# Projections of a second attention layer issued during the first layer's tail, and expert slot tiles gathered by token number

## The diff under test

For the second layer, three groups of normalised tokens are staged in a buffer of their own during the last group of the first layer, and the fourth behind its residual. Projections, squares and windows of the four groups are interleaved with the tail of the first layer. ScalarE reads q, k and v straight from PSUM, GpSimd subtracts for q and VectorE for k. The window keys of the second layer are the first 32 in place of the last 32, and the shifts go out in two halves. Key rows of three groups are stored and loaded ahead of the fourth. In the routing, VectorE makes one-hot matrices of slot row and slot tile for each token tile, 16 matmuls sum them to a map from slot to token number, and GpSimd gathers each of the 24 slot tiles from token rows in DRAM, at most four in flight, before it scatters the results. The cleared slot rows, both scatters of before and the reload are gone.

```diff
-            store_parts(1)
-            load_k(1, 0)
...
+            for g in range(GROUPS - 1):
+                store_keys(1, g)
+                store_queries(1, g)
+            load_k(1, 0, 0, GROUPS - 1)
             load_q(GROUPS, 0, shifts=False)
-            store_shifts(1)
+            turn_half_shifts(0)
+            store_keys(1, GROUPS - 1)
+            store_half_shifts(0)
+            load_k(1, 0, GROUPS - 1)
+            load_q(GROUPS, 0, rows=False)
+            store_queries(1, GROUPS - 1)
+            turn_half_shifts(1)
+            load_q(GROUPS, 1)
+            store_half_shifts(1)
             sp.wait_ge(s_flag, 2)
...
-            sp.wait_ge(s_id0, 7)
-            for a in range(2):
-                sp.dma_start(xs_rows.rearrange("(j p) (a d) -> p j a d", p=P, a=2)[:, :, a, :],
-                             zeros[:, :].unsqueeze(1).to_broadcast([P, SLOT_TILES, D])).then_inc(s_moe_w, 16)
-            sp.wait_ge(s_rc, 9)
-            sp.dma_start(slot_rows.rearrange("(p j) o -> p (j o)", p=P), nobody[:, :]).then_inc(s_moe_w, 16)
             for G in range(GROUPS + 1, 2 * GROUPS):
                 load_q(G, 0)
                 load_q(G, 1)
...
+            for g in range(GROUPS):
+                sp.wait_ge(s_xg, 2 * GROUPS + g + 1)
+                sp.dma_start(token_rows.rearrange("(t p) c -> p t c", p=P)[:, g * TPG:(g + 1) * TPG, :],
+                             xy[:, g * TPG:(g + 1) * TPG, :, :].rearrange("p t a d -> p t (a d)")
+                             ).then_inc(s_rows, 16)
...
+            for i in range(2):
+                pool.wait_ge(s_mt[i], 16 * TILES // 2)
+            query_rest(0)
+            query_low(0)
+            query_rest(1)
             guess(3, EARLY, TILES)
+            query_low(1)
             guess(4, EARLY, TILES)
+            for g in range(2, GROUPS):
+                query_rest(g)
+                query_low(g)
...
-            pool.wait_ge(s_place, 2)
-            pool.wait_ge(s_moe_w, 32 * E + 48)
-            for t in range(TILES):
-                nc.gpsimd.indirect_dma_start(xs_rows, bass.IndirectOffsetOnAxis(place_i[:, t:t + 1], 0),
-                                             xy[:, t, :, :].rearrange("p a d -> p (a d)"), None).then_inc(s_scat, 16)
-            pool.wait_ge(s_place, 3)
-            for t in range(TILES):
-                nc.gpsimd.indirect_dma_start(slot_rows, bass.IndirectOffsetOnAxis(row_i[:, t:t + 1], 0),
-                                             token[:, t:t + 1], None).then_inc(s_ids, 16)
-            pool.wait_ge(s_slot, 16)
+            pool.wait_ge(s_rows, 16 * GROUPS)
+            pool.wait_ge(s_qk, 2 * LUNITS)
+            pool.wait_ge(s_index, 1)
+            for j in range(SLOT_TILES):
+                if j >= GATHERS:
+                    pool.wait_ge(s_gat[j % GATHERS], 16 * (j // GATHERS))
+                nc.gpsimd.indirect_dma_start(slots[:, j, :], None, token_rows,
+                                             bass.IndirectOffsetOnAxis(slot_source[:, j:j + 1], 0)
+                                             ).then_inc(s_gat[j % GATHERS], 16)
+            pool.wait_ge(s_index, 2)
...
+            def second_keys(g):
+                G = GROUPS + g
                 cols = slice(g * QG, (g + 1) * QG)
...
+                act.wait_ge(s_k_ps, G + 1)
+                if g >= 2:
+                    act.wait_ge(s_rest, 2 * GROUPS + g - 1)
+                    act.wait_ge(s_kn_ps, G - 1)
+                nc.scalar.activation(kf[g % 2], Sp[:, 1, :], ACT.Copy).then_inc(s_kf, 1)
+                nc.scalar.activation(Ks[:, 0, cols], Sp[:, 1, :], ACT.Copy).then_inc(s_round, 1)
+                nc.scalar.activation(sqk[g % 2], Sp[:, 1, :], ACT.Square).then_inc(s_sqk, 1)
+            def second_queries(g):
+                G = GROUPS + g
+                cols = slice(g * QG, (g + 1) * QG)
+                act.wait_ge(s_q_ps, G + 1)
+                if g >= 2:
+                    act.wait_ge(s_rest_q, g - 1)
+                nc.scalar.activation(qf[g % 2], Sp[:, 0, :], ACT.Copy, scale=SCALE).then_inc(s_qf, 1)
+                nc.scalar.activation(Qs[:, 0, cols], Sp[:, 0, :], ACT.Copy, scale=SCALE).then_inc(s_round, 1)
+                nc.scalar.activation(sqq[g % 2], Sp[:, 0, :], ACT.Square, scale=SCALE).then_inc(s_sqq, 1)
...
+            def second_middles(g):
+                cols = slice(g * QG, (g + 1) * QG)
+                act.wait_ge(s_rest, 2 * GROUPS + g + 1)
+                nc.scalar.activation(Ks[:, 1, cols], kr[g % 2], ACT.Copy).then_inc(s_round, 1)
+                act.wait_ge(s_rest_q, g + 1)
+                nc.scalar.activation(Qs[:, 1, cols], qr[g % 2], ACT.Copy).then_inc(s_round, 1)
...
+            second_tokens(0)
+            for g in range(GROUPS):
+                second_keys(g)
+                second_queries(g)
+                second_values(g)
+                if g < GROUPS - 2:
+                    second_tokens(g + 1)
+                second_middles(g)
+                if g == GROUPS - 2:
+                    second_tokens(g + 1)
+            act.wait_ge(s_qs, 2 * GROUPS)
...
+            def second_turn(g):
+                pe.wait_ge(s_xg, GROUPS + g + 1)
+                if g:
+                    pe.wait_ge(s_xT, GROUPS + g)
+                else:
+                    pe.wait_ge(s_exp, FIRST_EXP[1])
+                for tt in range(TPG):
+                    last = nc.tensor.transpose(X[:, 0, tt * P:(tt + 1) * P], staged[:, g * TPG + tt, :], ident[:, :])
+                last.then_inc(s_xt_ps, 1)
...
+            def second_windows(g):
+                pe.wait_ge(s_kbd, 3)
+                pe.wait_ge(s_round, 4 * (GROUPS + g) + 4)
+                for t in range(g * TPG, (g + 1) * TPG):
+                    if t >= 2:
+                        pe.wait_ge(s_win, TILES + t - 1)
+                    elif t == 1:
+                        pe.wait_ge(s_res, GROUPS)
+                    window_scores(1, t, Mi if t % 2 else Sp[:, 3, :])
+            def second_prologue():
+                G = GROUPS - 1
+                second_turn(0)
+                tail_outputs(G, 0)
+                second_keys(0)
+                second_queries(0)
+                tail_outputs(G, 1)
+                second_values(0)
+                tail_outputs(G, 2)
+                second_turn(1)
+                tail_outputs(G, 3)
+                tail_transpose(G)
+                second_norms(0)
+                tail_project(G)
+                second_keys(1)
+                second_queries(1)
+                second_values(1)
+                second_turn(2)
+                second_norms(1)
+                second_windows(0)
+                second_keys(2)
+                second_queries(2)
+                second_values(2)
+                second_norms(2)
+                second_windows(1)
+                second_turn(3)
+                second_keys(3)
+                second_windows(2)
+                second_queries(3)
+                second_values(3)
+                second_norms(3)
+                second_windows(3)
...
+            for t in range(TILES):
+                if t % (TILES // 2) == 0:
+                    pe.wait_ge(s_place, 2 + 2 * t // TILES)
+                last = mm(Sp[:, 2, 0:SLOT_TILES], in_row[:, t, :], in_tile[:, t, :], start=(t == 0),
+                          stop=(t == TILES - 1), skip_group_check=True)
+            last.then_inc(s_map, 1)
...
+            def half_shifts(u):
+                dve.wait_ge(s_win, TILES + (u + 1) * TILES // HALVES)
+                half = slice(u * TILES // HALVES, (u + 1) * TILES // HALVES)
+                link(v.tensor_scalar(ngm[:, half, :], mx[:, half, :], -1.0, -SHIFT[1], ALU.mult, ALU.add))
+                split(ngm[:, half, :].rearrange("p t h -> p (t h)"), ok[:, half, :].rearrange("p t h -> p (t h)"),
+                      half_parts[:, u, 0], half_parts[:, u, 1], half_parts[:, u, 2]).then_inc(s_ms, 1)
+            def second_prologue():
+                G = GROUPS - 1
+                copy_outputs(G, QUADS - 1)
+                for i in range(2):
+                    dve.wait_ge(s_mt[i], 16 * TILES // 2)
+                tail_normalise(G, 0)
+                tail_normalise(G, 1)
+                key_rest(0)
+                tail_normalise(G, 2)
+                tail_normalise(G, 3)
+                key_low(0)
+                tail_copy(G)
+                key_window(1, 0)
+                tail_residual(G)
+                dve.wait_ge(s_res, GROUPS)
+                statistics(x, EARLY)
+                moments(EARLY, TILES)
+                key_norms(1, 0)
+                inverse_deviations(3, EARLY, TILES, lambda: key_rest(1))
+                for t in range(EARLY, TILES):
+                    done = normalise(y[:, t, :], x, t)
+                link(done)
+                moments_of_normalised(EARLY, TILES)
+                inverse_deviations(4, EARLY, TILES, lambda: key_norms(1, 1))
+                stage(GROUPS - 1)
+                key_low(1)
```

(201 more changed lines are left out.)

434 lines of the change are left out of this document (196 added, 238 removed).

## What the kernel has to compute

```python
q = xq @ wq.T + bq                       # layer 1, per head of 8; k, v alike; S 2048, D 128, H 16
top = top_k(relu(q_idx @ k_idx.T), 64)   # over the first 1984 keys, for each token
x = x + softmax(q @ [k[top], k_last_64].T / sqrt(8)) @ [v[top], v_last_64] @ wo.T + bo
z = layernorm(x)                         # layer 2
z = z + attention(layernorm(z) * ln1_w + ln1_b, w_qkv) @ w_proj   # all 2048 keys
r = layernorm(z) * ln2_w + ln2_b
e = argmax(r @ gate_w + gate_b)          # one of 8 experts for each token
z = z + gelu(r @ w1[e]) @ w2[e]          # hidden width 512
return x + z
```

## The kernel as it stood

| what | us |
|---|---|
| time, median of 3 runs (range) | 1389.76 (1387.97 to 1390.29) |
| the profiled execution's time | 1392.31 |
| its span | 1390.6 |
| PE busy | 1188.4 |
| ACT busy | 1022.7 |
| DVE busy | 505.3 |
| POOL busy | 81.9 |

### One profiled run, no edit

One profiled execution on the slowest core, in us unless ns is written; L12 is line 12 of the kernel. 1 busy time (PEld: TensorE's weight loads), 2 busy tenths in 40 slices (PEclk: granted clock), 3 DMA queues, 4 the chain that ended last, 5 costly groups with the idle time before them and its releaser, 6 DMA issues.

```text
span 1390.6 us, 27573 instructions
## 1 busy us (share of the span) xinstructions
PE 1188.4 (85%) x11383; PEld 330.9 (24%) x11384; DVE 505.3 (36%) x2077; ACT 1022.7 (74%) x968; POOL 81.9 (6%) x94
## 2 busy tenths in 40 slices
PE   4842699999999999999967499999999999998257
PEld 2310122222222222222224111121112112211157
DVE  5899288517860687020027400010001003100424
ACT  2300588888889888999944099999999998997034
POOL 2100000000000000010000000000000001000366
PEclk9955699999999999999978689999999999999579
DMA  2742101101120012000004490000000000000040
GB/s 72 208 76 42 29 17 32 29 15 17 29 32 15 17 29 32 15 2 2 2 1 143 107 271 13 1 13 1 13 13 1 13 1 13 1 0 1 34 120 30
DMA packets 85076, 52.34 MB, mean 38 GB/s; under 512 B 42878, under 2 KB 81600, under 8 KB 84934
## 3 DMA queue, kind: packets, MB, share of 16 engines
q1 hardware_dynamic: 82886, 47.24, 14.9%
q0 software_dynamic: 2048, 3.16, 0.7%
HBM read 22.11 MB, written 19.81 MB: 30 GB/s over the span
## 4 chain that ended last, share of the span: by engine, by line
PE 61%; issue 17%; DVE 11%; ACT 7%; POOL 2%; DMA 2%; SPq 0%; POOLq 0%; DVEq 0%; ACTq 0%
PE Po L887 25%; PE SX L864 16%; ACT Pb L684 7%; PE SX L873 7%; PE Po L789 3%; DVE cand L1280 3%; PE SX L1045 2%; PE Po L1055 1%; PE Po L899 1%; PE SX L772 1%; POOL sorted_tokens L622 1%; DVE sw L1266 1%; DVE cand L1289 1%; DVE top L1288 1%; DVE Mq L1293 1%
## 5 line engine op out<-in xcount | busy, mean ns | idle before, releaser
L684 ACT ACTIVATE Pb<-SX 128x1024 f32<-128x1024 f32 (+1 forms) x854 | 959.3, 1206 | 215.2 <-PE SX L873 158.8
L887 PE MATMUL Po<-Pb,VA 128*9 128x512 f32 x4096 | 538.9, 598 | 6.6 <-DVE OT L1380 4.7
L864 PE MATMUL SX<-QA,KA 51*128 51x512 bf16 x2048 | 406.5, 388 | 35.5 <-ACT Pb L684 21.4
L1380 DVE COPY OT<-Po 128x512 f32<-128x512 f32 x32 | 22.1, 692 | 583.6 <-PE Po L887 550.2
L864 PEld LDWEIGHTS SX<-QA,KA 51*128 51x128 bf16 x2048 | 94.5, 93 | 518.6 <-ACT Pb L684 427.2
L1280 DVE MAX8 cand<-sw 128x8 f32<-128x32 f32 x1024 | 122.7, 198 | 2.2
L873 PE MATMUL SX<-MT,masking 32*32 32x512 bf16 x4096 | 112.5, 388 | 0.6 <-issue 0.6
L887 PEld LDWEIGHTS Po<-Pb,VA 128*9 128x9 f32 x4096 | 61.4, 88 | 173.2 <-issue 161.9
L578 POOL TENSOR_TENSOR rs<-ve,mhalf 128x12 f32<-128x12 f32 (+2 forms) x7 | 14.6, 2084 | 1200.4 <-DVE ve L1102 1200.4
L696 ACT ACTIVATE attT<-SX,colb 128x128 f32<-128x128 f32 x24 | 10.9, 457 | 64.9 <-PE SX L1037 64.9
L1266 DVE SCALAR_TENSOR_TENSOR sw<-Po,xy 128x512 f32<-128x512 f32 x48 | 33.2, 692 | 66.2 <-PE Po L789 63.0
(11 more groups left out here) (182 smaller groups left out, 628.8 us busy)
## 6 DMA issues: line engine op xcount, KB each, us to landing
KA<-k_rows SPq DMA_DIRECT2D x16, 384.0 KB, 11.7
QA<-q_rows SPq DMA_DIRECT2D x32, 192.0 KB
k_rows<-Ks SPq DMA_DIRECT2D x40, 128.0 KB, 1.8
q_rows<-Qs SPq DMA_DIRECT2D x40, 128.0 KB, 1.8
MT<-in_w SPq DMA_DIRECT2D x16, 256.0 KB, 6.9
sorted_tokens<-Mq SPq DMA_DIRECT2D x2, 1536.0 KB, 11.6
KA<-sorted_tokens SPq DMA_DIRECT2D x8, 384.0 KB, 6.4
xy<-in_x SPq DMA_DIRECT2D x4, 256.0 KB, 3.8
```

Of the source, the lines that this page charges most:

```text
L684: nc.scalar.activation(Pb[:, u % WRING:u % WRING + w, :], SX[:, u % RING:u % RING + w, :], ACT.Exp).then_inc(s_exp, 1)
L864: last = mm(SX[:, u % RING, :], KA[rows, j, kt * P:(kt + 1) * P], QA[rows, j, :], start=True, stop=a == 1, skip_group_check=True)
L887: last = mm(Po[32 * R:32 * R + VW, 0, :], VA[:, BLOCKS * g4 + rr, 4 * hq + R, :], Pb[:, (4 * m + R) % WRING, :], start=(r == 0), stop=(r = ...
```

## Measured

Faster: a run takes 1.8% less time than it did.

The changed kernel takes 1365.72 us (median of 4 runs, 1364.62 to 1366.38) against 1390.03 us for the kernel before on the same chip. The ratio is 0.9823, with a 95% interval of 0.981 to 0.9837. The profiled execution has a span of 1364.6 us, 26.0 us under the 1390.6 us of before.

The account below looks back on a forecast made before the run. The prediction took a serial round of TensorE, VectorE, ScalarE and SyncE's queue to bound the gap between layers, and GpSimd's 48 indirect DMAs the tail: 1390 - 21 - 5 = 1364 us, range 1350 to 1379 us.

Parts of the forecast that it names:

- The gap between the layers: Last exponential of layer 1 to first scores of layer 2: first scores near 776 us, a gain of 20 us.
- the fourth group's low key part: Between the layers: the last group's low part of its keys was estimated ready at 760 us.
- The queue behind it: SyncE's in-order queue before layer 2's scores: 18 issues at 0.60 us, 11 us, with about 5 us of landings 16 us.
- Two root guesses: Fourth group's norm between the layers: GpSimd's two root guesses queue behind query work; no separate size given.
- Each group's window maxima: Between the layers: each group still needs four window maxima of 0.70 us beside its matmuls.
- The removed slot clearing: Clearing of slot rows dropped: adds perhaps 1 us of gain.
- The routing: Tail behind layer 2: GpSimd's 24 gathers and 24 scatters take 61 us, so the gain is 4 to 5 us, not 12.
- The map's 16 matmuls: Routing: 16 small matmuls at 0.47 us each, 7.5 us, partly overlapped.
- a failed bound: First 32 keys as window fail the bound; slow branch's 1024 chunk maxima bring about 2100 us; slower overall had chance 0.04.
- a low TensorE clock: Interleaved prologue between the layers: a smaller threat, moving first scores towards 790 us; slower overall had chance 0.04.

## Afterwards

### Why the prediction was right, and where it was not

**Main cause.** The kernel became 24.3 us faster (1390.03 to 1365.72 us), and 20.8 us of it come from the stretch between the two layers: with the new projections alone and the old routing the kernel took 1369.8 us. In the changed kernel the time from the last exponential of layer 1 to the first scores of layer 2 is 64.6 us, in the kernel before 85.6 us. The larger part is that three of four token groups need nothing of the last residual and are projected while that residual is made and normalised. With all projections held back until the fourth group was staged, the kernel took 1377.3 us, 11.6 us more. Only some 2 of these 11.6 us belong to the overlap with the first layer's tail (1367.8 us with the tail put first); 9.5 us belong to the wait for the fourth group's norm, in which VectorE waits twice for a power function on GpSimd. Of these 9.5 us, 7.8 are the later start of the first turn (732.0 against 724.2 us), and the rest was not traced. The other 9 us or so of that stretch are the spread of copies and subtractions over ScalarE and GpSimd, the order of the windows and the shifts sent in halves, which no run took apart. In the trace with everything held back, first turn to last window took 44.8 us (732.0 to 776.7) where before took 48.3 us (732.4 to 780.6), and from the last window to the first scores 11.2 us passed where 15.6 us had.

**The gap between the layers, forecast 20 us less, first scores near 776 us.** Right as a number: 774.3 us, 21.0 us less. The estimate that the fourth group's low key part would be ready at 760 us was also near, 758.9 us, but that part is not on the chain of waits.

**The queue behind it, forecast as 18 issues of 0.60 us and 5 us of landings, 16 us from the fourth group's low key part to the first scores.** The sum was right (15.4 us), its path and makeup wrong, and that it came out is luck. This is the step that failed. The chain goes through the third group's low key part, whose stores start at 749.6 us. The first half of the shifts was ready at 750.9 us, but its transpose, left out of the sum, was issued only at 757.6 us, behind the third group's key and query stores, two key loads and two query loads. It took 6.36 us, and the shift stores waited for it until 764.0 us. The fourth group's key stores cost 0.45 to 0.5 us an issue, six took 2.9 us, and they ran in the shadow of the transpose. With the windows last and the key stores ahead of the transpose it took 2.89 us, first scores came at 772.7 us, and the kernel took 1363.3 us.

**Two root guesses (the power functions) queued behind query work on GpSimd.** Right for the first: it started at 726.4 us, 1.9 us after its input was ready, right behind a query subtraction of 1.16 us. The second started at 731.2 us, 0.1 us after its input, and queued behind nothing. A cost beside it was not foreseen: a 128x4 `tensor_scalar` of VectorE that takes 0.17 us alone took 1.17 us beside a GpSimd subtraction.

**Each group's window maxima, forecast to stand in front of the fourth group's low key part.** Right, and without weight. With all 16 put behind the projections that part was ready at 747.5 us instead of 758.9, but the windows themselves ended at 762.7 us, in the changed kernel at 763.2 us. That TensorE and VectorE together bound this stretch fits both figures and was not tested by itself.

**The removed slot clearing, forecast 1 us.** Not distinguishable from noise. From first scores to gate scores the kernel with the new projections and the clearing took 501.9 us, the changed one without it 501.7 us; with the old projections it was 502.5 us with the clearing and 501.6 us without.

**The routing, forecast 4 to 5 us and not 12.** Right in mechanism and nearly in size: with the new routing alone the kernel took 1386.7 us, 3.9 us less. The first slot tile is transposed 10 us earlier, but GpSimd must issue 24 gathers and 24 scatters, forecast as 61 us (48 times 1.28, though the forecast's own price of one is 1.26; the trace has 1.25 us for a gather and 1.29 us for a scatter). They took 61.7 us from the first start to the last start, with 1.76 us of idle time in it before one gather, and 60.0 us with the new routing alone. In the changed kernel the last one started at 1359.4 us, 8.9 us behind the last result tile's start on VectorE. With 12 of the 24 scatters left out the kernel took 1357.3 us, 8.4 us less. The map's 16 matmuls were forecast at 7.5 us and took 7.04 us.

**The ways to be slower, a failed bound with its slow branch of exact maxima, and a low TensorE clock between the layers.** Neither came. The bound held, so the slow branch did not run. TensorE's clock was higher where the forecast feared it low, as the table by stretch shows, first a row of the kernel before, then three of the changed kernel (us, PE busy, PEld busy, DVE busy, ACT busy, POOL busy, granted clock, DMA share, GB/s):

```profile
720.00:740.00 20.00, 8.95 (x32) 6.09 (x31) 10.48 (x39) 3.05 (x6) 2.01 (x2) 0.52 0.00 0
```

```profile
720.00:740.00 20.00, 12.51 (x50) 6.62 (x50) 13.19 (x40) 5.25 (x11) 4.29 (x4) 0.86 0.41 134
740.00:760.00 20.00, 16.11 (x73) 8.05 (x74) 10.43 (x20) 10.08 (x19) 4.62 (x4) 0.97 0.46 129
760.00:780.00 20.00, 7.08 (x28) 1.66 (x30) 7.28 (x20) 4.58 (x4) 1.59 (x11) 0.63 0.57 141
```

Between 720 and 740 us the granted clock was 0.86 where before had 0.52 with TensorE busy for 8.95 of 20 us: with projections in the tail and beside the norm the engine is busy for 12.5 us and stays mostly at its upper level. Between 760 and 780 us it was lower than before, 0.63 against 0.83: there TensorE is busy for 7.1 us and waits for SyncE's queue.

### What to carry to other kernels

When a stage waits for a residual, ask which of its pieces truly need it: here three quarters did not, and the hole that paid was hardly the tail's matmuls but the norm's ping-pong between two engines (9.5 us of 11.6). Before moving an expensive start forward, count what the engine that issues the end must still issue: the expert loop started 10 us earlier and gave 4, since 48 indirect DMAs at 1.25 to 1.29 us are longer than the loop that they serve (48.8 us). In a queue that issues in order, look at what stands ahead of a small transfer that others wait for: here the transpose of the shifts was issued 6.7 us after its input was ready. What moving it ahead of the loads would give was not run.

### What the runs showed of the hardware that was not expected

An engine's tiny instruction can be blocked for the whole of a neighbour's. VectorE and GpSimd in the changed kernel's timeline, and the same instruction before:

```profile
727.69 0.16 DVE L1299 TENSOR_TENSOR rt<-rt,ve 128x4 f32<-128x4 f32 x1
727.87 1.15 POOL L628 TENSOR_TENSOR Mq<-Pb,Qs 128x512 bf16<-128x512 f32 x1 [0.48 <-ACT Qs L757]
727.88 1.17 DVE L1300 TENSOR_SCALAR rt<-rt 128x4 f32<-128x4 f32 x1
```

```profile
726.82 0.17 DVE L1109 TENSOR_SCALAR rt<-rt 128x4 f32<-128x4 f32 x1
```

And with the query work held back behind both power functions:

```profile
726.56 0.17 DVE L1299 TENSOR_SCALAR rt<-rt 128x4 f32<-128x4 f32 x1
```

In the changed kernel it started 0.01 us behind GpSimd's subtraction and ended 0.03 us behind its end. The Trainium skill, page "SBUF — State Buffer", section "Who interferes with whom", states that VectorE in a two-port mode, which `tensor_scalar` can enter, and GpSimd take a shared port pair for a whole instruction, and that the later one fully blocks. The trace agrees: 1.17 us beside the subtraction, 0.17 us without it. The instruction is on the chain of waits and lengthens it by 1.0 us, part of the price of moving the query subtractions to GpSimd.

The price of an indirect DMA on GpSimd did not follow its bytes. A scatter of 128 single token numbers (4 bytes a row) in the kernel before, and a gather of 128 rows of 1 KB in the changed one:

```profile
1329.28 0.96 POOL L626 DMA_INDIRECT slot_tokens<-Mq  x1 [0.30 <-issue]
```

```profile
1300.42 0.95 POOL L676 DMA_INDIRECT KA<-token_rows,Mq  x1 [0.30 <-issue]
```

Both hold GpSimd for 1.25 to 1.26 us. So in this kernel the number of indirect DMAs counts. The change went from 56 of them (16 token scatters, 16 number scatters, 24 output scatters) to 48.

The transpose of shifts by DMA took 2.75 us before, for all shifts at once and with little traffic beside it. For half of them it took 6.36 us right behind four loads, and 2.89 us where these loads had been issued 5 us earlier. That the loads were the cause was not tested by itself.
